# Normalised rows of the second batch moved to ScalarE, and the first batch's last LayerNorm to VectorE

## The edit

For groups 2 and 3 GpSimd now computes only a shift, minus the mean times the reciprocal deviation (`shift`), and ScalarE makes the normalised rows with one activation a tile, x times scale plus shift. The last LayerNorm and the residual sum of groups 0 and 1 are made by VectorE, by the code that groups 2 and 3 had. The f16 weights of the second hidden layer and of the output layer are still written by GpSimd. The orders of instructions on all four engines were changed as well: on GpSimd some of the weights come earlier; on TensorE the data products of groups 2 and 3 and the transposes of groups 1 and 2 stand at other places; on VectorE `residual(2)` and `moments2(2)` come earlier.

```diff
@@ -152,8 +153,8 @@
         pow0_ready = sem("pow0_ready")
         gq_ready = sem("gq_ready")
         norm2_vec = sem("norm2_vec")
-        norm2_pool = sem("norm2_pool")
-        norm3_ready = sem("norm3_ready")
+        norm2_act = sem("norm2_act")
...
@@ -353,20 +353,15 @@
                 pool.wait_ge(pow0_ready, g + 1)
                 normalise(0, g, x[:, g], nrm[:, g], pow0[:, g, 0:GT], range(GT), n_rows_pool)

-            def norm2(g):
-
+            def shift(g):
+
+                pool.wait_ge(base_ready[2], g + 1)
+                s = step(nc.gpsimd.tensor_scalar(neg_mean[:, 2, g], mv[:, 2, g, :, 0], -1.0, 0.0,
+                                                 ALU.mult, ALU.add))
                 pool.wait_ge(rstd_ready[2], g + 1)
-                normalise(2, g, x1[:, g], nrm[:, g], rstd[:, 1, g], range(GT), norm2_pool)
-
-            def norm3(g):
-
-                pool.wait_ge(rstd_ready[3], g + 1)
-                normalise(3, g, y[:, g % 2], y2[:, g % 2], rstd[:, 2, g], range(GT), norm3_ready)
-
-            def result(g):
-
-                pool.wait_ge(norm3_ready, g + 1)
-                nc.gpsimd.tensor_tensor(x1[:, g], x1[:, g], y2[:, g % 2], ALU.add).then_inc(out_ready, 1)
+                pool.wait_ge(pool_step, s)
+                nc.gpsimd.tensor_tensor(shift2[:, g], neg_mean[:, 2, g], rstd[:, 1, g],
+                                        ALU.mult).then_inc(shift2_ready, 1)

             def weights_high(i):

...
@@ -381,33 +376,29 @@
             nc.gpsimd.memset(warm[:], 0.0).then_inc(warm_set, 1)
             nc.gpsimd.memset(ones[:], 1.0).then_inc(ones_set, 1)
             pool.wait_ge(pool_step, step(nc.gpsimd.memset(neg_half[:], -0.5)))
+            n_rows(2)
             row_length(0)
+            n_rows(3)
             row_length(1)
-            n_rows(2)
-            n_rows(3)
+            rstd_pow(1, 0)
             row_length(2)
-            rstd_pow(1, 0)
+            weights_high(0)
             rstd_pow(2, 0)
+            weights_high(1)
             rstd_pow(1, 1)
+            row_length(3)
             rstd_pow(2, 1)
-            row_length(3)
-            weights_high(0)
-            weights_high(1)
             weights_high(2)
             weights_high(3)
-            weights_high(4)
             rstd_pow(1, 2)
             rstd_pow(1, 3)
             rstd_pow(2, 2)
-            norm2(2)
+            shift(2)
+            weights_high(4)
             rstd_pow(2, 3)
-            norm2(3)
+            shift(3)
             rstd_pow(3, 0)
-            norm3(0)
-            result(0)
             rstd_pow(3, 1)
-            norm3(1)
-            result(1)
             rstd_pow(3, 2)
...
@@ -455,6 +446,14 @@
                 act.wait_ge(loaded, 16)
                 nc.scalar.activation(w_his[:, scaled(c):scaled(c) + 1024], wf[:, c:c + 1024], ACT.Copy,
                                      scale=W_SCALE / LO_SCALE).then_inc(w_his_act, 1)
+
+            def norm2(g):
+
+                act.wait_ge(shift2_ready, g - BG + 1)
+                for t in range(GT):
+                    ins = nc.scalar.activation(nrm[:, g, t], x1[:, g, t], ACT.Identity, bias=shift2[:, g, t:t + 1],
+                                               scale=rstd[:, 1, g, t:t + 1])
+                ins.then_inc(norm2_act, 1)

...
@@ -549,43 +548,43 @@
             relu_sums(1, [2])
             softplus_exp(1)
             relu_sums(1, [3])
+            softplus_ln(1)
             z_positive(1)
-            softplus_ln(1)
             relu_sums(1, [4])
             relu_sums(1, [5])
             z_size(2)
+            weights_scaled(1)
             softplus_exp(2)
             relu_sums(1, [6])
             relu_sums(1, [7])
+            a_high(0)
+            weights_high(2)
+            z_size(3)
+            z_positive(2)
+            softplus_exp(3)
             softplus_ln(2)
-            z_positive(2)
-            a_high(0)
-            z_size(3)
-            softplus_exp(3)
             softplus_ln(3)
             nc.scalar.preload_act_table_set("silu_and_others")
             silu(0, [0])
             silu(0, [1])
-            weights_scaled(1)
-            silu(0, [2])
+            z_positive(3)
             up_hi(0, 0)
             a_high(1)
+            silu(0, [2])
             silu(0, [3])
             up_hi(0, 1)
             up_hi(0, 2)
+            weights_scaled(2)
+            up_hi(0, 3)
             silu(1, [0])
-            z_positive(3)
             silu(1, [1])
-            weights_scaled(2)
-            weights_high(2)
-            up_hi(0, 3)
+            up_hi(1, 0)
             silu(1, [2])
             silu(1, [3])
             nc.scalar.preload_act_table_set("gelu_and_others")
             gelu(0, 0, [0])
-            up_hi(1, 0)
+            gelu(0, 0, [1])
             up_hi(1, 1)
-            gelu(0, 0, [1])
             up_hi(1, 2)
             gelu(0, 0, [2])
             up_hi(1, 3)
@@ -595,10 +594,12 @@
             gelu(0, 1, [2])
             gelu(0, 1, [3])
             gelu(1, 0, [0])
+            norm2(2)
             gelu(1, 0, [1])
+            a_high(2)
             gelu(1, 0, [2])
             gelu(1, 0, [3])
-            a_high(2)
+            norm2(3)
             gelu(1, 1, [0])
             gelu(1, 1, [1])
...
@@ -733,7 +734,7 @@
                 if g < BG:
                     pe.wait_ge(norm2_vec, g + 1)
                 else:
-                    pe.wait_ge(norm2_pool, g - BG + 1)
+                    pe.wait_ge(norm2_act, g - BG + 1)
                 for t in range(GT):
...
@@ -835,18 +836,18 @@

             def ffn(general):

-                attn_data(2)
                 up(0, general, [0])
                 up(0, general, [1])
+                attn_data(2)
+                a_transpose(1)
                 up(0, general, [2])
-                a_transpose(1)
                 up(0, general, [3])
+                attn_data(3)
                 up(1, general, [0])
                 up(1, general, [1])
-                attn_data(3)
+                hidden(0, 0, general, [0])
                 up(1, general, [2])
                 up(1, general, [3])
-                hidden(0, 0, general, [0])
                 hidden(0, 0, general, [1])
                 attn_counter(2)
                 attn_counter(3)
@@ -859,8 +860,8 @@
                 hidden(1, 0, general, [0])
                 hidden(1, 0, general, [1])
                 hidden(1, 0, general, [2])
+                a_transpose(2)
                 hidden(1, 0, general, [3])
-                a_transpose(2)
                 hidden(1, 1, general, [0])
                 hidden(1, 1, general, [1])
                 up(2, general, [0])
@@ -919,17 +920,17 @@
...
@@ -1102,8 +1103,6 @@
                 dve.wait_ge(down_ready, downs.index((g, h)) + 1)
                 if g == 0:
                     dve.wait_ge(s3_in, 16)
-                if g >= BG:
-                    dve.wait_ge(norm3_ready, g - 1)
                 ts = tiles(h)
                 nc.vector.tensor_tensor(y[:, g % 2, ts[0]:ts[-1] + 1],
                                         down_bank(g, h)[:, half_cols(h)].rearrange("p (t d) -> p t d", t=len(ts)),
@@ -1114,9 +1113,7 @@

                 dve.wait_ge(down_read, downs.index((g, h)) + 1)
                 moments_plus(3, g, y[:, g % 2], EPS * W_SCALE * W_SCALE, tiles(h))
-                if g >= BG:
-                    dve.wait_ge(out_ready, g - 1)
-                    centre3(g, tiles(h))
+                centre3(g, tiles(h))

             def result(g, h=None):

@@ -1127,7 +1124,7 @@
                     dve.wait_ge(vec_step, step(nc.vector.reciprocal(rstd[:, 2, g, t], root3[:, t])))
                 else:
                     dve.wait_ge(rstd_ready[3], g + 1)
-                dve.wait_ge(centred3, g - 1 + (h or 0))
+                dve.wait_ge(centred3, g + 1 + (h or 0))
                 for t in ts:
                     ins = nc.vector.scalar_tensor_tensor(out=x1[:, g, t], in0=y2[:, g % 2, t],
...
@@ -1230,58 +1227,60 @@
             softplus_low(1)
             norm2(0)
             attn_moments(1)
-            softplus_sum(2)
             a_low(0)
             residual(1)
             moments2(1)
-            scale_data(2)
+            softplus_sum(2)
+            softplus_hi(2)
+            norm2(1)
             gate(0, 0)
-            norm2(1)
             gate(0, 1)
+            softplus_sum(3)
+            a_low(1)
             gate(0, 2)
-            a_low(1)
             gate(0, 3)
             gate_low(0, 0)
-            gate(1, 0)
             gate_low(0, 1)
-            gate(1, 1)
-            scale_data(3)
             gate_low(0, 2)
             gate_low(0, 3)
-            softplus_sum(3)
-            softplus_hi(2)
+            gate(1, 0)
+            gate(1, 1)
+            softplus_low(2)
             softplus_hi(3)
-            softplus_low(2)
+            scale_data(2)
             softplus_low(3)
+            scale_data(3)
+            weights_low(2)
             gate(1, 2)
```

(83 more changed lines are left out.)

## The computation

```python
def _L0_attn_ref(data, W1, b1, W2):
    sq = jnp.sum(data * data, axis=-1, keepdims=True)
    normed = data * jax.lax.rsqrt(jnp.maximum(sq, 1e-12))
    sim = jnp.einsum('bnd,bmd->bnm', normed, normed)
    counter = jnp.sum(jax.nn.relu(sim), axis=-1, keepdims=True)
    counter = jax.nn.softplus(counter @ W1 + b1)
    return jnp.concatenate([data, counter], axis=-1) @ W2
...
def _tlin(x, w, s):
    return jnp.einsum('bsi,oi->bso', x, w) * s
h = jax.nn.silu(_tlin(x, w1_w, w1_s)) * _tlin(x, w2_w, w2_s)
h = jax.nn.gelu(_tlin(h, h1_w, h1_s), approximate=False)
h = jax.nn.gelu(_tlin(h, h2_w, h2_s), approximate=False)
return _tlin(h, w3_w, w3_s)
...
x = x + _layernorm(_L0_attn_ref(_layernorm(x, axis=-1), ...), axis=-1)
x = x + _layernorm(_L0_ffn_ref(_layernorm(x, axis=-1), ...), axis=-1)
```

## Where the time went without the edit

| | before |
|---|---|
| median of 3 runs | 139.58 us (139.06 to 139.97) |
| the profiled execution's own time | 139.64 us |
| span in the profile | 137.9 us |
| TensorE matmul busy | 120.5 us (87%) |
| VectorE busy | 110.5 us (80%) |
| ScalarE busy | 108.3 us (79%) |
| GpSimd busy | 44.1 us (32%) |
| mean granted TensorE clock | 0.982 |

### One profiled run, no edit

One profiled execution on the slowest core, in us unless ns is written; L12 is line 12 of the kernel. 1 busy time (PEld: TensorE's weight loads), 2 busy tenths in 40 slices (PEclk: granted clock), 3 DMA queues, 4 the chain that ended last, 5 costly groups with the idle time before them and its releaser, 6 DMA issues.

```text
span 137.9 us, 2413 instructions
## 1 busy us (share of the span) xinstructions
PE 120.5 (87%) x756; PEld 64.6 (47%) x756; DVE 110.5 (80%) x360; ACT 108.3 (79%) x181; POOL 44.1 (32%) x68
## 2 busy tenths in 40 slices
PE   6978999999975779999999599899999999999800
PEld 2333365656462334654444247346533444778600
DVE  0979997798999999998999952898988764488780
ACT  3137999999999999998777559999997777857720
POOL 2010660002332984002419980000199950012000
PEclk9999999999999999999999999999999999999975
DMA  4999200000000000000000000000002010001102
GB/s 159 274 322 394 73 0 0 5 0 2 0 5 0 0 0 0 0 2 5 0 0 2 0 0 5 0 0 0 0 2 76 7 75 1 0 0 39 42 15 71
DMA packets 3758, 5.43 MB, mean 39 GB/s; under 512 B 416, under 2 KB 1824, under 8 KB 3744
## 3 DMA queue, kind: packets, MB, share of 16 engines
q1 hardware_dynamic: 3744, 5.25, 11.3%
HBM read 4.20 MB, written 1.05 MB: 38 GB/s over the span
## 4 chain that ended last, share of the span: by engine, by line
PE 34%; DVE 25%; ACT 20%; issue 10%; POOL 6%; DMA 2%; DVEq 0%; ACTq 0%
PE ps_two L744 11%; PE ps_two L747 11%; DVE stats L964 5%; ACT relu_sink L437 5%; DVE x L1047 3%; ACT gelu_f L518 3%; POOL rstd L338 3%; POOL nrm L347 3%; DVE ho_lo L1089 3%; PE ps_up L744 2%; DVE gate_f L1082 2%; PE ps_up L747 2%; DVE mv L967 2%; DVE nrm L1060 2%; DMA x<-data 2%
## 5 line engine op out<-in xcount | busy, mean ns | idle before, releaser
L338 POOL TENSOR_TENSOR rstd<-base,neg_half 128x4 f32<-128x4 f32 x11 | 13.6, 1238 | 65.4 <-DVE base L974 65.4
L744 PE MATMUL ps_two<-he_hi,w_hi 128*128 128x512 f16 (+1 forms) x80 | 25.4, 336 | 0.3
L747 PE MATMUL ps_two<-he_lo,w_his 128*128 128x512 f16 (+1 forms) x80 | 25.4, 336 | 0.0
L744 PE MATMUL ps_two<-ho_hi,w_hi 128*128 128x512 f16 x64 | 24.2, 379 | 0.3 <-ACT gelu_f L518 0.2
L747 PE MATMUL ps_two<-ho_lo,w_his 128*128 128x512 f16 x64 | 24.2, 379 | 0.0
L518 ACT ACTIVATE gelu_f<-ps_two,colk 128x512 f32<-128x512 f32 (+1 forms) x36 | 22.8, 634 | 0.0
L514 ACT ACTIVATE ho_hi<-ps_two,colk 128x512 f16<-128x512 f32 (+1 forms) x20 | 12.0, 602 | 8.9 <-PE ps_two L747 8.8
L437 ACT ACTIVATE relu_sink<-ps_up 128x1024 f32<-128x1024 f32 x16 | 16.4, 1027 | 1.0 <-PE ps_up L677 1.0
L1082 DVE SCALAR_TENSOR_TENSOR gate_f<-ps_up,colk,silu_f 128x512 f32<-128x512 f32 x16 | 11.8, 748 | 5.5 <-issue 4.7
L1066 DVE CUSTOM_DVE_ANT_0 ho_lo<-gelu_f,ho_hi 128x512 f16<-128x512 f32 (+1 forms) x20 | 11.3, 581 | 5.6 <-ACT gelu_f L518 5.5
L744 PE MATMUL ps_up<-a_hi,w_hi 128*128 128x512 f16 x32 | 12.1, 378 | 4.2 <-DVE gate_f L1082 3.2
(11 more groups left out here) (129 smaller groups left out, 257.4 us busy)
## 6 DMA issues: line engine op xcount, KB each, us to landing
wf<-h_w SPq DMA_DIRECT2D x2, 1024.0 KB, 9.2
x<-data SPq DMA_DIRECT2D x4, 256.0 KB, 3.3
wf<-up_w SPq DMA_DIRECT2D x1, 512.0 KB, 5.8
out<-x SPq DMA_DIRECT2D x2, 256.0 KB, 2.1
out<-x SPq DMA_DIRECT2D x4, 128.0 KB, 1.7
wf<-w_w SPq DMA_DIRECT2D x1, 256.0 KB, 10.5
aw<-attn_w SPq DMA_DIRECT2D x1, 128.0 KB, 3.8
ident<-identity SPq DMA_DIRECT2D x1, 64.0 KB, 2.8
```

The lines of the kernel that those rows point to most:

```text
L338: nc.gpsimd.tensor_tensor(rstd[:, n - 1, g], base[:, n - 1, g], neg_half[:, 0:GT], ALU.pow).then_inc(rstd_ready[n], 1)
L744: nc.tensor.matmul(dst, w_hi[:, w], hi, start=first, stop=False)
L747: return nc.tensor.matmul(dst, w_for_lo, lo, start=False, stop=last)
```

## Measured

New time over old: 1.0171, so slower.

The changed kernel takes 142.47 us (median; 142.18 to 142.51) against 139.72 us for the kernel before, a ratio of 1.0171 (95% interval 1.0136 to 1.0207). By the ratio it is slower by 1.7%, about 2.4 us; the two medians stand 2.75 us apart. A time 1.8 us shorter was forecast, and the measured one lies above the forecast range. The span in the profile went from 137.9 to 140.6 us.

A forecast was written before the change was run, and what follows sets the result against it. The prediction took TensorE as the bound where the change acts, and the ScalarE and VectorE chains feeding it where it stands still. Its terms, 1.5 + 0.6 - 0.3 = 1.8 us less, gave 137.8 us, range 136.0 to 140.2.

The forecast's parts named there:

- 0.6 us back in the first stage: 43 to 54 us: data products and a hidden block fill holes in 3.5 us of idle TensorE; gain 0.6 us.
- The wait for GpSimd's rows goes, 1.5 us: Before group 2's transposes: ScalarE makes four tiles in at most 1.2 us, so TensorE's 1.5 us idle wait should go.
- VectorE's 4 us more cost 0.3 us: Last LayerNorm on VectorE, behind 94 us: some 4 us added where slack was expected; 0.3 us charged for delayed low parts.
- The way to the other side: Late shift holds up GELUs, PSUM banks and TensorE, VectorE's 4 us delays gates: 140.6 us; slower by over 1%: 0.13.

The follow-up runs named there:

- the two moves by themselves: Normalised rows on ScalarE and last LayerNorm on VectorE, with the kernel before's orders; ScalarE's group 2 rows after gelu(1,0,[1]), against the kernel before: 140.25 us, ratio 0.9993.
- the gate first: Changed kernel, but gate(0,0) ahead of VectorE's group 1 rows and up(0,[2]) ahead of their transposes: 141.25 us, ratio to the kernel before 1.0077.
- both edits: Changed kernel with GpSimd's first four weight pieces after VectorE's group 1 rows, and gate(0,0) and up(0,[2]) ahead of rows and transposes: 141.07 us, ratio 1.0087.

## Looking back

### Why the prediction was wrong

**The main cause.** The forecast was 137.8 us and the kernel took 142.47. It lost 3.1 us between 38 and 62 us, in the first stage of the feed-forward part, and 2.0 us of it because GpSimd's pieces of f16 weights were moved beside VectorE's normalised rows of the first batch. Four tiles of rows took 1.84 and 2.73 us instead of 1.12 and 1.40, TensorE stood still for 4.36 us in front of their transposes, and ran at half clock for over 3 us afterwards, which cost another 1.3 us. With nothing but the weights put back behind the rows, the kernel took 139.95 us, ratio 1.0002 (0.9972 to 1.0032) to before.

**"0.6 us back in the first stage" was the step that failed.** The forecast counted a gain there, and the stage lost 3.1 us. I read the new TensorE order as data products put into holes, and took VectorE's fullness as the only limit. I did not go through GpSimd's part of the diff at all for its effect on VectorE. The profile of before had the sign of it: one of the last row tiles took 0.65 us where the median was 0.34, just as GpSimd began its weights. The section "Who interferes with whom" of the Trainium skill's page "SBUF — State Buffer" says that, where VectorE works in a mode that takes the port pair it shares with GpSimd, whoever issues first holds the pair for its whole instruction and the other waits. The runs agree: four tiles took 1.11 us, 0.28 us a tile, without GpSimd's weights beside them, and 2.73 us, 0.68 us a tile, with them. The forecast also read a sum for a place: of the 3.2 us in which TensorE waited for gates in the kernel before, only 2.4 us lay in this stage and 0.8 us in a later one.

**Nor did I follow the order between engines there.** The transposes of group 1 were moved ahead of an `up` block, and on VectorE the rows ahead of the gate that frees this block's PSUM banks. So the block, whose operands were ready, waited for the rows on both engines. With the gate and that block put back in front, and GpSimd's weights left early, the kernel took 141.25 us (1.0077). With both put right it took 141.07 us (1.0087), not less, as the first SiLU was late by 1.5 us (45.29 against 43.82 us): VectorE waited 1.27 us for it, and TensorE 3.3 us for the gate, where it had waited 2.1 us before the change. The two edits relieve one idle stretch, so their gains don't add.

**The idle stretch cost more than its length.** The forecast had no term for the clock. With 18 matmuls on unused data in the gap the clock stayed at full speed and the kernel took 141.01 us, 1.5 us less than the changed one, though the rows came as late as ever. In the profile of the kernel with the late weights TensorE idled for 2.7 us and the clock fell too, with the same mean of 0.84 from 43 to 54 us as in the changed kernel, so what the late weights gave back in that profile is not the clock. Over the runs it can be in part: two of the ten runs with late weights had a mean clock of 0.988, and none of the four of the changed kernel was above 0.968.

**"The wait for GpSimd's rows goes, 1.5 us" was right in its place.** The wait vanished, and TensorE gained 1.3 us on the kernel before at that point; 0.4 us went back into the next two gates. At that place ScalarE's four tiles were mis-sized: at most 1.2 us was said, 1.64 us was measured, 487 ns for one tile in the median. I had taken the cost from a copy of 256 columns without per-partition operands, and misread it: 0.29 us was its step in the chain, the copy itself took 0.39 us. The wait went all the same, as the rows had their place early enough. The Trainium skill, page "ScalarE: Activation LUTs", section "What ACT_TABLE_LOAD costs", gives 186 ns plus 0.833 ns a column for an activation and some 93 ns for each per-partition pointer operand; an estimate from that page for 128 columns with a pointer scale and a pointer bias is 479 ns, and the trace agrees with its 487 ns.

**"VectorE's 4 us more cost 0.3 us": nothing was lost there, by the place of the new work only.** In the changed kernel nothing is lost behind 94 us (2.55 us behind at 88.74 us, 2.34 at the last matmul), as the results stand where TensorE does not wait for VectorE. With the same moves in the old orders, with the results of group 0 ahead of needed low parts, they cost a 0.6 us wait.

**The way to the other side was named wrongly.** I had as the danger a late shift that holds up ScalarE's rows and GELUs, and gates delayed by VectorE's added work, at 140.6 us. ScalarE never waited for the shift. The rows can still come too late by their place in ScalarE's order: with the old orders and the rows of group 2 behind the block's last GELU the kernel took 144.41 us, TensorE waited 2.9 us for them and the clock fell behind the wait (0.80 from 77 to 94 us), while with these rows two GELU pairs earlier it took 140.25 us. The changed kernel avoids it. What struck was a collision that I had not listed.

**What stays open.** With the weights late the first stage is still 1.1 us longer than before in the profile. Six matmuls at half clock there took 1.1 us more than usual, which is enough to account for it. ScalarE's new order, with a weight cast of 1.05 us and two more activations ahead of the first SiLU, makes that SiLU 1.4 us late; whether it costs time by itself was not tried. Why the clock falls in one execution and not in another after the same wait isn't shown either. And the two moves by themselves were level with before (0.9993), so no run here shows them as a gain in time, although the changed kernel makes up 1.3 us where the rows of group 2 were awaited.

### What to carry to other kernels

When a diff moves work on an idle engine, list what the other engines do at the new time, not only what waits for it. VectorE and GpSimd slow each other in some instructions: find such pairs by comparing the minimum, the median and the maximum time of the same instruction in the trace (334, 342 and 646 ns for the rows in the kernel before). When TensorE's order is fixed, an item moved forward makes everything behind it wait for its inputs, and a wait of two to four microseconds can be paid a second time in clock. Compare mean granted clocks before a difference of a microsecond between two profiles is given a cause.

### What the runs showed of the hardware that was not expected

- VectorE's `tensor_scalar` f32 to f32 of 128x128 in SBUF took 333 ns at least and 710 ns in the median of the eight row tiles of the changed kernel, most of which shared time with GpSimd's casts; GpSimd's own spacing stayed at 0.70 us. With the casts later all eight took 340 to 347 ns.
- It goes the other way too: in the kernel before, GpSimd's casts of 128x512 took 0.62 us, and 0.93 and 0.94 us beside VectorE's low parts (`scalar_tensor_tensor`, 128x512 f16), and those low parts took 0.91 us; one took 1.15 us beside GpSimd's residual sum, where the median was 0.69. In the changed kernel none took over 0.70 us.
- The wait for GpSimd's rows of group 2 in the kernel before fits the same pattern. These four tiles took 3.84 us while VectorE wrote low parts of the weights, and the same tiles of group 3 took 2.76 us, so 1.1 us of the 1.5 us wait may have been such a collision; no run moved VectorE's weights away to test it. GpSimd and VectorE in the kernel before:

```profile
73.88 3.84 POOL L347 TENSOR_SCALAR nrm<-x,neg_mean,rstd 128x128 f32<-128x128 f32 x4
75.12 3.14 DVE L1145 SCALAR_TENSOR_TENSOR w_lo<-wf,w_hi 128x1024 f16<-128x1024 f32 x3
79.64 2.76 POOL L347 TENSOR_SCALAR nrm<-x,neg_mean,rstd 128x128 f32<-128x128 f32 x4
```

- The granted clock did not go by the length of the idle stretch alone. After a wait of 2.09 us it stayed at 1.00 in the profile of the kernel before and fell in that of the two moves with the rows earlier (0.84), which has the same orders up to there. After a wait of 3.30 us it fell with the gate first (0.69) and stayed at 1.00 with both edits. After 2.74 and 4.36 us it fell.
- This goes into the spread of the times: over 24 runs of the kernel before, the fastest took 138.97 us at a mean granted clock of 0.987 and the slowest 140.85 us at 0.971.
- Eighteen matmuls that do no useful work bought 1.5 us.
